# Statistics, additions and waits placed differently between the turns of a recurrent kernel

### Which function is being tuned?

```python
h = relu(layernorm(x))
for Wg, bg in ((Wg0, bg0), (Wg1, bg1)):
    h = relu(adj @ (h @ Wg + bg))
for p in 1, 2, 3, 4:                       # p tokens per window
    wins = h[:, :nw * p].reshape(B * nw, p, H)
    last = lstm_last(Wih[p-1], Whh[p-1], bih[p-1], bhh[p-1], wins)
    h[:, idx] = last                       # idx: last token of each window
x = x + h                                  # "turn": transpose h, add x
h = relu(layernorm(x))                     # statistics, norm
agg = A_hat @ h                            # "agg"
z = agg @ W1.T + b1                        # "hid"
x = x + batchnorm(relu(batchnorm(z)) @ W2.T + b2)

# one LSTM step
c = sigmoid(f) * c + sigmoid(i) * tanh(g)
h = sigmoid(o) * tanh(c)
```

### Which lines change?

VectorE makes the layer norm statistics of a slot (`stats_of`) in the next turn, between the cell and the state, and no longer behind the turn. In round 3 (counting from 0) the additions of batches 8, 9 and 10 to x stand there too; the transposes of batches 8 to 11 use two banks by turns; and ScalarE's copy of the even tokens comes behind the first gate of the next turn. On TensorE, in every round, a step behind the first awaits the state's low part behind the three matmuls of the input for the first gate, and no longer ahead of them.

```diff
+LAST_TURNED = LATE - PER_ROUND
+IN_NEXT_TURN = range(LAST_TURNED, LATE - 1)
...
+        def turn_ps(n):
+            return pre_ps if n >= LAST_TURNED and n % 2 else post_ps
...
# ScalarE
+            def even_later(g):
+                r, chain, p, step, sub, nb = TURNS[g]
+                return p == 1 and r == ROUNDS - 1
...
                         .then_inc(gates_act, 1)
+                    if j == 0 and g > 0 and even_later(g - 1):
+                        even_tokens(g - 1)
...
-                    if not splits and TURNS[slot][2] == 1:
+                    if not splits and TURNS[slot][2] == 1 and not even_later(slot):
                         even_tokens(slot)
...
# VectorE
+            def stats_of(slot):
+                for kind, n in PRE_AFTER[slot]:
+                    if kind == "stats":
+                        stats_pre(n)
+                for kind, n in POST_AFTER[slot]:
+                    if kind == "stats":
+                        stats_post(n)
...
                     nc.vector.tensor_tensor(c_, i_, g_, ALU.mult).then_inc(cell_ready, 1)
+                if g > 0:
+                    for kind, n in POST_AFTER[g - 1]:
+                        if kind == "turn" and n in IN_NEXT_TURN:
+                            turned(n, turn_ps(n))
+                    stats_of(g - 1)
                 dve.wait_ge(tanh_ready, g + 1)
...
                             if kind == "turn":
-                                turned(n, post_ps)
+                                if n not in IN_NEXT_TURN:
+                                    turned(n, turn_ps(n))
...
-                            elif kind == "stats":
-                                stats_post(n)
...
# TensorE
-                    if step > 0:
-                        pe.wait_ge(step_lo, STEP_AT[PREV[g]])
...
                     last = product(ps, [part[:, p - 1, gt, :] for part in wih], inputs, True, step == 0)
                     if step > 0:
+                        if j == 0:
+                            pe.wait_ge(step_lo, STEP_AT[PREV[g]])
                         last = product(ps, [part[:, p - 2, gt, :] for part in whh],
...
                             pe.wait_ge(z_ready, 2 * n)
+                        elif n == LAST_TURNED + 1:
+                            pe.wait_ge(pre_lo, 3 * BATCHES)
+                        elif n > LAST_TURNED:
+                            pe.wait_ge(x1_ready, n - 1)
                         else:
                             pe.wait_ge(x1_ready, n)
-                        turn(n, post_ps)
+                        turn(n, turn_ps(n))
```

More of the change, by code:

```diff
@@ L653, in agg_out, with even_tokens @@
                 nc.scalar.activation(agg[i][0][:, :], ps[:, :], ACT.Copy).then_inc(agg_hi, 1)
+            def even_later(g):
+                r, chain, p, step, sub, nb = TURNS[g]
+                return p == 1 and r == ROUNDS - 1
+            def even_tokens(g):
+                r, chain, p, step, sub, nb = TURNS[g]
+                act.wait_ge(h_done, g + 1)
+                if r > 0:
+                    act.wait_ge(turn_mm, batch_of(r - 1, chain, sub) + 1)
+                nc.scalar.activation(h32[:, chain, 0::2, sub], cell[:, tile_of(g), 0:T // 2], ACT.Copy)\
+                    .then_inc(even_done, 1)
             def lstm_turn(g):
@@ L683, in lstm_turn @@
                     .then_inc(tanh_ready, 1)
[L685 to L692, removed]
             for slot in range(N_SLOTS):
@@ L999, in _ @@
                                     pre_unit(kind, n, pre_ps, 0)
-                            elif kind == "stats":
-                                stats_pre(n)
-                            else:
+                            elif kind == "norm":
                                 normed(n, x_pre[:, n % 2, :], nrm[0], pre_nhi, pre_nlo)
@@ L1006, in _ @@
                             if kind == "turn":
-                                turned(n, post_ps)
+                                if n not in IN_NEXT_TURN:
+                                    turned(n, turn_ps(n))
                             elif kind == "agg":
                                 agg_out(n, post_ps, 1)
-                            elif kind == "stats":
-                                stats_post(n)
                             elif kind == "norm":
                                 normed(n, y_post[:, :], nrm[1], post_nhi, post_nlo)
-                            else:
+                            elif kind in ("hid0", "hid1"):
                                 hid_stats(n, int(kind[-1]))
```

### What did one profiled run look like?

How to read it: one execution, slowest core, us unless ns; L and a number is a source line. 1 busy time by engine, 2 the same in 40 slices (tenths; PEclk the granted TensorE clock), 3 DMA queues, 4 the chain that set the end, 5 groups by cost and what they waited for, 6 DMA issues and landing times.

```text
span 552.8 us, 8009 instructions
## 1 busy us (share of the span) xinstructions
PE 508.3 (92%) x2712; PEld 429.4 (78%) x2712; DVE 417.9 (76%) x952; ACT 348.6 (63%) x676; POOL 179.9 (33%) x293
## 2 busy tenths in 40 slices
PE   7998997899998999999999999999679998798996
PEld 5787775889886889898877798998567987675565
DVE  3687787888868888686688886775876888877866
ACT  2545756647576566575776675666757777447944
POOL 4503033213302744244008540610061414245520
PEclk9999999999999999999999999999989999999999
DMA  8303000000011112020120200011810000510008
GB/s 243 102 20 97 0 1 19 21 0 21 2 37 59 38 58 76 2 77 2 57 78 20 77 28 30 2 58 66 334 39 20 20 1 20 192 38 0 2 0 304
DMA packets 17452, 31.20 MB, mean 56 GB/s; under 512 B 1498, under 2 KB 6020, under 8 KB 17284
## 3 DMA queue, kind: packets, MB, share of 16 engines
q1 hardware_dynamic: 16420, 30.17, 16.0%
q10 hardware_dynamic: 992, 0.52, 0.5%
HBM read 19.16 MB, written 11.53 MB: 56 GB/s over the span
## 4 chain that ended last, share of the span: by engine, by line
PE 47%; DVE 28%; ACT 10%; issue 8%; POOL 3%; POOLq 1%; DVEq 1%; DMA 1%; ACTq 0%
PE gate_ps L1134 9%; PE gate_ps L1136 8%; PE gate_ps L1135 8%; ACT gate L682 4%; PE pre_ps L1134 3%; PE pre_ps L1136 3%; PE pre_ps L1135 3%; PE post_ps L1134 3%; PE post_ps L1136 2%; PE post_ps L1135 2%; ACT gate L672 2%; DVE cell L965 2%; DVE cell L960 2%; DVE gate L970 2%; DVE hstep_lo L790 2%
## 5 line engine op out<-in xcount | busy, mean ns | idle before, releaser
L672 ACT ACTIVATE gate<-gate_ps,gate_bias 128x256 f32<-128x256 f32 (+2 forms) x312 | 162.6, 562 | 38.6 <-PE gate_ps L1136 36.5
L1134 PE MATMUL gate_ps<-by_class_hi,wih_hi 128*128 128x256 f32 (+2 forms) x264 | 85.9, 325 | 13.0 <-issue 10.6
L682 ACT ACTIVATE gate<-cell 128x512 f32<-128x512 f32 (+2 forms) x88 | 45.3, 515 | 70.9 <-DVE cell L960 42.8
L423 POOL TENSOR_TENSOR by_class_lo<-h,by_class_hi 128x256 fp32r<-128x256 f32 (+1 forms) x40 | 35.2, 881 | 150.5 <-ACT by_class_hi L680 150.5
L1136 PE MATMUL gate_ps<-by_class_lo,wih_hi 128*128 128x256 f32 (+2 forms) x264 | 84.0, 318 | 0.0
L1135 PE MATMUL gate_ps<-by_class_hi,wih_lo 128*128 128x256 f32 (+2 forms) x264 | 83.9, 318 | 0.0
L1134 PEld LDWEIGHTS gate_ps<-by_class_hi,wih_hi 128*128 128x128 f32 x264 | 50.2, 190 | 21.0 <-issue 13.2
L1134 PE MATMUL gate_ps<-hstep_hi,whh_hi 128*128 128x256 f32 (+2 forms) x192 | 60.3, 314 | 0.0
L1136 PE MATMUL gate_ps<-hstep_lo,whh_hi 128*128 128x256 f32 (+2 forms) x192 | 60.2, 314 | 0.0
L1135 PE MATMUL gate_ps<-hstep_hi,whh_lo 128*128 128x256 f32 (+2 forms) x192 | 60.2, 313 | 0.0
L1135 PEld LDWEIGHTS gate_ps<-by_class_hi,wih_lo 128*128 128x128 f32 x264 | 50.2, 190 | 3.6
(11 more groups left out here) (304 smaller groups left out, 1268.3 us busy)
## 6 DMA issues: line engine op xcount, KB each, us to landing
x_pre<-in_x SPq DMA_DIRECT2D x16, 256.0 KB, 2.8
x<-in_x SPq DMA_DIRECT2D x16, 256.0 KB, 2.8
z_spill<-z_ring SPq DMA_DIRECT2D x8, 512.0 KB, 2.9
z_back<-z_spill SPq DMA_DIRECT2D x8, 512.0 KB, 6.7
x_spill<-x SPq DMA_DIRECT2D x12, 256.0 KB, 2.0
x_back<-x_spill SPq DMA_DIRECT2D x1, 3072.0 KB, 11.3
out<-x_back SPq DMA_DIRECT2D x12, 256.0 KB, 2.0
x<-in_adj SPq DMA_DIRECT2D x1, 1024.0 KB, 5.6
```

Of the source, the lines that this page charges most:

```text
L423: nc.gpsimd.tensor_tensor(lo, states, f32(hi), ALU.subtract).then_inc(later_lo, 1)
L672: nc.scalar.activation(gate[:, tile_of(g), gt, 0:size], gate_ps[k % GATE_BANKS][:, 0:size], ACT.Tanh if gt == G_GATE else ACT.Sigmoid, bia ...
L682: nc.scalar.activation(gate[:, tile_of(g), G_GATE, 0:size], cell[:, tile_of(g), 0:size], ACT.Tanh)\
L1134: nc.tensor.matmul(ps, w[0], m[0], start=start, stop=False)
```

### How fast was the old version?

| what | value |
| --- | --- |
| median of 3 runs | 557.73 us (556.35 to 560.5) |
| profiled execution | 555.08 us, span 552.8 us |
| TensorE matmul busy | 508.3 us (92%) |
| VectorE busy | 417.9 us (76%) |
| ScalarE busy | 348.6 us (63%) |
| GpSimd busy | 179.9 us (33%) |
| TensorE busy, 200 to 300 us | 96.40 of 100 us |
| TensorE busy, 300 to 382 us | 80.63 of 82 us |
| TensorE busy, 388 to 394, 394 to 400, 400 to 406 us | 4.15, 4.37, 3.21 of 6 us |
| granted clock, 400 to 406 and 406 to 412 us | 0.88 and 0.84 of full speed |
| TensorE busy, 430 to 480 us | 44.91 of 50 us |

### What was expected?

TensorE was taken to set the pace through most rounds, VectorE at the start of round 3. Gains of 2.3 + 0.7 + 2 + 0.5, less a little, about 5 us, gave 552.8 us, range 548.5 to 557.5.

### Faster or slower?

Faster: a run takes 2.3% less time than it did.

The changed kernel takes 544.65 us as the median (543.45 to 546.5); the kernel before, run beside it, takes 557.61 us. The ratio is 0.9769, with a 95% interval of 0.9741 to 0.9797: 12.96 us faster, by the medians. The profiled execution takes 545.15 us, with a span of 541.9 us.

The account below looks back on a forecast made before the run.

Parts of the forecast that it names:

- VectorE's time saved brings nothing through most of the rounds: Most rounds: TensorE sets the pace, 80.63 us busy of 82 before the last round, so saving VectorE time gains nothing.
- The later wait for the state: Eight other TensorE waits, 7.8 us together: three early matmuls take 0.35 to 0.7 us off each, about 2 us in all.
- The start of round 3: Start of round 3, VectorE the chain: turns of 3.4 instead of 3.85 us, TensorE's wait ending 2.3 us earlier.
- The clock: Start of round 3: a shorter TensorE gap may keep the granted clock from falling, 1.4 us, half counted: 0.7.
- Statistics off VectorE's chain late in round 3: Late in round 3: statistics leaving VectorE's chain save about 0.5 us.
- The way to the other side: Statistics delay states and GpSimd's norm, 1 us on some ten turns: about 562 us; slower by over 1%: 0.08.

### Why was the prediction wrong?

The prediction was 552.8 us, with a range of 548.5 to 557.5; 544.65 us were measured. The direction was right, and the size of the gain, about 5 us, was less than half of it.

The main cause of the outcome: there are turns, seen best in rounds 1 and 2, in which VectorE's list, worked through in order, has no slack, and between each cell and its state it stood still 0.70 us for ScalarE's tanh. Layer norm statistics of some 1.2 us, put into that gap, made such a turn shorter by the gap (from 5.12 to 4.34 us where it was read). With the statistics alone moved, the kernel took 548.07 us beside 556.78, a gain of 8.71 us where the whole change gained 12.96; the whole change without them took 552.2.

1. **That VectorE's time saved brings nothing through most of the rounds, because TensorE sets the pace there, is the step that failed.** It was read from TensorE's busy share, 80.63 of 82 us ahead of the last round. With the statistics alone moved, rounds 1 and 2 became 2.72 and 2.12 us shorter and round 0 1.91 us, by the start of ScalarE's tanh of the cell, a marker that comes once in each turn. A high share over 100 us says that TensorE has much to do, not that it is never late: in the kernel before, its short waits in round 1 (0.79 us for the state, 1.03 us for a unit's result on ScalarE) are the places where it came to the end of what VectorE's list had let through. VectorE, from 170 to 191 us of that round, had no idle time but the 0.70 us per turn. With the statistics alone moved, such waits fell from 3.7 us in rounds 1 and 2 to 0.2. The Trainium skill, Perfetto Trace Analysis, section Identifying the Most-Contended Engine, says to optimize the engine with the highest occupancy first, and to judge TensorE not by its matmuls' busy share but by MFU (the share of its peak rate that it reaches) and the busy share of its weight loads. Here the matmuls had 92%, the weight loads 78% and VectorE 76%: by weight loads the two engines are nearly even, and the gain came from idle time of the lower one.

2. **The later wait for the state was put at about 2 us outside the start of round 3; alone it is worth 1 us or nothing in the whole kernel.** With that wait alone moved behind the input's matmuls the kernel took 555.93 us beside 556.78, at a ratio whose interval reaches 1.0006. In rounds 1 and 2 two waits of 0.79 us for the state went and two of about the same length came at the next thing that VectorE's list delivers: the wait had only moved.

3. **The start of round 3 was read rightly, and its size was about right.** Expected was a turn of 3.4 instead of 3.85 us (3.84 to 3.91 by the marker), with the additions in VectorE's gap and two banks; it is 3.34 (the tanh of turns 1 and 2 starts at 384.08 and 387.42 us). Some 3 us were expected there, 0.7 of them from the clock; with round 3's part of the change alone the kernel took 554.13 us, a gain of 2.65 us by the medians, and its round 3 became 3.05 us shorter by the marker.

4. **The clock was counted at half of 1.4 us, and gave nothing back.** TensorE's gap of 2.8 us at the start of round 3, at the state, was expected to become shorter and the granted clock perhaps not to fall behind it. That gap went, but one of 2.53 us came one turn sooner, at the p = 2 input of the second chain (0.52 us before), and the granted clock fell behind it: 0.72 over 6 us, where before it was 0.88 and 0.84 over two such stretches, a loss of the same size.

5. **Statistics off VectorE's chain late in round 3 were put at 0.5 us.** From turn 15 to turn 21 of round 3 the marker gained 1.09 us in the changed kernel, 0.70 with the statistics alone.

6. **The way to the other side did not come.** The prediction feared states held up by statistics, at 1 us a turn. The state does wait for the rest of the statistics, but that time was on VectorE's list before as well, ahead of the next cell. That the place matters was shown by the statistics put in the next turn too, but behind its state: then the gaps stay empty, rounds 1 and 2 gain 0.53 and 0.06 us, and 560.28 us were measured, slower than before (557.55).

What stays open: how the gain of the statistics splits between layer norms of the first and of the second layer; why round 0 loses some 2.4 us, besides a lower clock in its first turns, when they stand behind the state; and how much of the differences in round 0 is the clock's.

### What carries over to other kernels?

Look for the chain stretch by stretch: an engine at 76% whose in-order list has, in some turns, no idle time but a fixed round trip to another engine can hold back one that shows 96%. Here independent work from elsewhere in the list paid inside that round trip; in the same turn, but outside the gap, it gained nothing. And where a wait is taken away ahead of other deliveries of the same late engine, look for it at the next of them before counting it.

### What did the runs show of the hardware?

VectorE was slowed beside GpSimd. In round 0 of the changed kernel, GpSimd and VectorE did this (start, duration, instruction), two lines of GpSimd and then two of VectorE:

```profile
98.11 1.17 POOL L429 TENSOR_TENSOR by_class_lo<-h,by_class_hi 128x340 fp32r<-128x340 f32 x1
99.83 0.92 POOL L429 TENSOR_TENSOR by_class_lo<-h,by_class_hi 128x340 fp32r<-128x340 f32 x1 [0.55 <-ACT by_class_hi L702]
```

```profile
98.42 1.40 DVE L920 TENSOR_TENSOR z_ring<-adj_t_hi,adj_t_lo 128x512 f32<-128x512 f32 x1
99.86 1.12 DVE L923 TENSOR_TENSOR z_ring<-z_ring,ident 128x128 f32<-128x128 f32 x1
```

Before, the same two VectorE instructions were these, while GpSimd did nothing beside them:

```profile
98.78 0.68 DVE L907 TENSOR_TENSOR z_ring<-adj_t_hi,adj_t_lo 128x512 f32<-128x512 f32 x1
99.50 0.40 DVE L910 TENSOR_TENSOR z_ring<-z_ring,ident 128x128 f32<-128x128 f32 x1
```

GpSimd's two took 1.17 and 0.92 us before as well, so it was not slowed. In the changed kernel each VectorE instruction starts just after a GpSimd instruction and ends near that one's end plus its own usual time (99.28 + 0.68 = 99.96 us for the first, which ended at 99.82). VectorE's next cell starts at 102.87 us instead of 102.12, and in the changed kernel the start of ScalarE's tanh went from 0.04 us earlier than before in turn 9 to 0.77 us later in turn 10. The Trainium skill, SBUF — State Buffer, section SBUF: two separate sides, says that of a VectorE instruction with two SBUF inputs and a GpSimd instruction that reads SBUF the one that starts first locks the other out for the whole instruction; these rows, in which GpSimd started first, agree to about 0.2 us.

The clock fell to its lower level (1.2 of 2.4 GHz) behind a gap at the start of round 3. In the changed kernel TensorE's matmuls behind the gap of 2.53 us:

```profile
393.37 0.80 PE L1158 MATMUL gate_ps<-by_class_hi,wih_hi 128*128 128x512 f32 x1 [2.53 <-DVE by_class_lo L803]
393.96 0.63 PE L1159 MATMUL gate_ps<-by_class_hi,wih_lo 128*128 128x512 f32 x1
394.39 0.63 PE L1160 MATMUL gate_ps<-by_class_lo,wih_hi 128*128 128x512 f32 x1
...
396.51 0.39 PE L1159 MATMUL gate_ps<-by_class_hi,wih_lo 128*128 128x512 f32 x1
```

They follow each other at 0.43 us, and at 0.23 us from 396.51 on. The granted clock of 392 to 398 us is 0.72. In the kernel before, the same fall came behind the gap of 2.79 us (0.88 and 0.84 of full speed).

The length of the gap alone does not tell whether the clock falls. At 51 us, ahead of the first turn, TensorE has the same gap of 1.87 us in all seven kernels; behind it the granted clock of 51 to 57 us was 0.72 in four of them and 1.00 in three. So a gain or loss of about 1 us in a single profile can be the clock's alone.
